# A two-branch graph layer: the first two row groups share their first chunks, and the last group orders its work by branch

## The edit

Groups 0 and 1 get a common order of 16 steps: for chunks 0, 1 and 2 the tile of group 0 and then that of group 1, then tiles 3 to 7 of group 0, then tiles 3 to 7 of group 1. Group 0 accumulates in two banks of the layer results, group 1 in the usual ones. Within a step h follows x2 directly, so h of chunk 0 is prepared before the last quarter of tile 0 is split. Statistics and moments become separate steps on VectorE, the first loads are issued in another order, and small inputs and weights load later.

The last group is taken out of the loop. Tiles 0 to 3 go as before; tiles 4 to 7 do all x2 products first and then all h products. The x2 layers run in hi/lo parts between the h products. The h layers run as float32 products in two halves of 256 columns, half 0 evicted by VectorE and half 1 by ScalarE, and the two halves of the output are stored from two queues.

```diff
-WARM = 9
+WARM = 10
+    PAIRED = 3
+    ORDER = ([(g, t) for t in range(PAIRED) for g in (0, 1)] + [(0, t) for t in range(PAIRED, TILES)]
+             + [(1, t) for t in range(PAIRED, TILES)])
+    SECOND = TILES + PAIRED
+        first_acc = layer_ps[1]
+        spare_ps = bank("spare_ps")
+        tail_merge_ps = [merge_ps[:, HALVES[0]], spare_ps[:, HALVES[1]]]
+        tail_layer_ps = [[layer_ps[0][H][:, HALVES[0]], layer_ps[1][X2][:, HALVES[1]]],
+                         [layer_ps[1][H][:, HALVES[0]], acc[X2][:, HALVES[1]]]]
...
# SyncE
+            load_x2(0)
+            for piece in pieces(0)[1:]:
+                load_piece(sp, 0, *piece)
+            for s in range(1, 2 * TILES):
+                if s >= RING:
+                    sp.wait_ge(adj_lo_done, s - RING + 1)
+                for piece in pieces(s):
+                    load_piece(sp, s, *piece)
+                for c in {1: (1,), 2: (2, 3), 4: (4, 5), 7: (6, 7)}.get(s, ()):
                     load_x(c)
+                if s < TILES:
+                    load_x2(s)
...
+            sp.wait_ge(y_done, GROUPS)
+            sp.dma_start(out_t[:, (GROUPS - 1) * ROWS:(GROUPS - 1) * ROWS + HALVES[0].stop],
+                         y_sb[:, HALVES[0]]).then_inc(res_in_y_out, 16)
...
# ScalarE
             split_x2(0)
-            for n, piece in enumerate(pieces(0)):
-                split_piece(0, *piece)
-                if n == 2:
-                    root_of_variance(0)
-            split_x2(1)
-            split_piece(1, *pieces(1)[0])
-            normalize(0)
-            split_piece(1, *pieces(1)[1])
-            split_h(0)
+            split_piece(0, *pieces(0)[0])
+            root_of_variance(0)
+            split_piece(0, *pieces(0)[1])
+            split_piece(0, *pieces(0)[2])
+            normalize(0)
+            split_h(0)
+            split_piece(0, *pieces(0)[3])
+            split_piece(1, *pieces(1)[0])
+            split_piece(1, *pieces(1)[1])
+            split_x2(1)
+            root_of_variance(1)
+            split_piece(2, *pieces(2)[0])
+            normalize(1)
+            split_h(1)
+            split_piece(2, *pieces(2)[1])
+            root_of_variance(2)
+            for s in range(3, 2 * TILES):
+                split_piece(s, *pieces(s)[0])
+                if s <= TILES:
+                    split_x2(s - 1)
+                    normalize(s - 1)
+                    split_h(s - 1)
...
+            for i in range(LAYERS):
+                act.wait_ge(tail_h_layer_done[1], i + 1)
+                act.activation(act_full[:, H, HALVES[1]], tail_layer_ps[i % 2][1], ACT.Relu,
+                               bias=layer_bias(i, H)).then_inc(tail_h_full_done[1], 1)
...
# TensorE
+            def first_aggregate(s):
+                g, t = ORDER[s]
+                banks, slot = (first_acc, acc)[g], s % RING
+                if g == 0:
+                    pe.wait_ge(x2_hi_done, t + 1)
+                    pe.wait_ge(x2_lo_done, t + 1)
+                for k, n, early in pieces(s):
+                    pe.wait_ge(*((adj_hi_done, s + 1) if early is None else (early_hi_done, early + 1)))
+                    add_blocks(X2, t, k, n, False, banks, slot)
+                    pe.wait_ge(*((adj_lo_done, s + 1) if early is None else (early_lo_done, early + 1)))
+                    mm = add_blocks(X2, t, k, n, True, banks, slot)
+                    if s == 0:
+                        fill()
...
+                if g == 0:
+                    pe.wait_ge(h_hi_done, t + 1)
+                    pe.wait_ge(h_lo_done, t + 1)
+                add_blocks(H, t, 0, KB_TILE, False, banks, slot)
+                add_blocks(H, t, 0, KB_TILE, True, banks, slot).then_inc(tile_used, 1)
...
+            for s in range(2 * TILES):
+                first_aggregate(s)
+                if s == SECOND + 1:
+                    pe.wait_ge(w_lo_done, 1)
+                if SECOND + 1 <= s < SECOND + 1 + LAYERS:
+                    layer(0, s - SECOND - 1)
+                if s == SECOND + 1 + LAYERS:
+                    merge(0)
...
+            def tail_x2_layer(i):
+                pe.wait_ge(tail_x2_lo_done, i + 1)
+                product(layer_ps[i % 2][X2][:, :], act_terms([(layer_mat(i, X2), X2)])).then_inc(tail_x2_layer_done, 1)
+
+            def tail_h_layer(i):
                 for half, cols in enumerate(HALVES):
+                    pe.wait_ge(tail_h_full_done[half], i + 1)
+                    pe.matmul(tail_layer_ps[i % 2][half], mat(w_raw, layer_mat(i, H)), act_full[:, H, cols],
+                              start=True, stop=True).then_inc(tail_h_layer_done[half], 1)
...
+            for t in range(RING, TILES):
+                add_blocks(H, t, 0, KB_TILE, False)
+                add_blocks(H, t, 0, KB_TILE, True).then_inc(tile_used, 1)
+                if t < TILES - 2:
+                    tail_x2_layer(t - RING)
+            tail_x2_layer(LAYERS - 1)
+            tail_h_layer(0)
+            tail_h_layer(1)
+            tail_x2_merge(0)
+            tail_h_layer(2)
+            tail_x2_merge(1)
+            for half, cols in enumerate(HALVES):
+                pe.wait_ge(tail_h_full_done[half], LAYERS + 1)
+                pe.matmul(tail_merge_ps[half], mat(w_raw, 2 * LAYERS), act_full[:, H, cols],
+                          start=False, stop=True).then_inc(merge_done, 1)
```

More of the change, by code:

```diff
@@ L134, in gnn_kernel @@
         act_full_done = sem("act_full_done")
-        last_layer_done = [sem("last_layer_done_x2"), sem("last_layer_done_h")]
-        last_full_done = sem("last_full_done")
+        tail_x2_full_done = sem("tail_x2_full_done")
+        tail_x2_hi_done = sem("tail_x2_hi_done")
+        tail_x2_lo_done = sem("tail_x2_lo_done")
+        tail_x2_layer_done = sem("tail_x2_layer_done")
+        tail_h_full_done = [sem("tail_h_full_done0"), sem("tail_h_full_done1")]
+        tail_h_layer_done = [sem("tail_h_layer_done0"), sem("tail_h_layer_done1")]
         y_done = sem("y_done")
@@ L163, in uses, with pieces, load_piece @@
             return g * (TILES // RING) + t // RING + 1
-        def pieces(t):
-            n = PIECES.get(t, 1)
-            return [(p * KB_TILE // n, KB_TILE // n, EARLY.index((t, p)) if p < n - 1 else None) for p in range(n)]
+        def pieces(s):
+            n = PIECES.get(s, 1)
+            return [(p * KB_TILE // n, KB_TILE // n, EARLY.index((s, p)) if p < n - 1 else None) for p in range(n)]
+        def load_piece(queue, s, k, n, early):
+            g, t = ORDER[s]
+            cols = slice(k * ROWS, (k + n) * ROWS)
+            queue.dma_start(adj_raw[:, s % RING, cols], adj_tiles[g, t, :, cols]).then_inc(
+                adj_landed[s % RING] if early is None else early_landed[early], 16)
         block = ctx.enter_context(nc.Block())
@@ L189, in load_x @@
                 sp.dma_start(x_raw[:, c % STAGE, :], x[:, c * CHUNK:(c + 1) * CHUNK]).then_inc(x_landed[c % STAGE], 16)
[L191 to L200, removed]
+            load_x2(0)
[7 more added lines that the diff above has]
+                for c in {1: (1,), 2: (2, 3), 4: (4, 5), 7: (6, 7)}.get(s, ()):
                     load_x(c)
-                if t == RING - 1:
+                if s < TILES:
+                    load_x2(s)
+                if s == TILES:
                     sp.dma_start(eps_sb[:, :], eps.to_broadcast([P, 2])).then_inc(small_landed, 16)
@@ L308, in _ @@
[L308 to L313, removed]
+                    load_residual(0)
+                    act.wait_ge(small_landed, 32)
+                    act.wait_ge(scale_done, 2)
+                    act.wait_ge(h_lo_done, TILES)
+                if s in (SECOND, SECOND + 1):
+                    take_aggregate(0, (X2, H)[s - SECOND], first_acc, SECOND)
@@ new lines, in _ @@
+                if s >= SECOND + 3:
+                    for b in (X2, H):
+                        take_layer(0, s - SECOND - 3, b)
+            for t in range(TILES):
+                split_tile(2, t)
+                if t == 0:
+                    for b in (X2, H):
+                        take_layer(0, LAYERS - 1, b)
+                if t == 1:
+                    act.wait_ge(act_lo_done, EVACS)
+                    for b in (X2, H):
+                        take_aggregate(1, b)
+                    store(0)
+                    load_residual(1)
+                if 3 <= t < 3 + LAYERS:
+                    for b in (X2, H):
+                        take_layer(1, t - 3, b)
@@ L314, in _, with group @@
+            store(1)
+            load_residual(2)
+            def group(g):
                 for t in range(TILES):
@@ L322, in _ @@
                 load_residual(g)
-            take_aggregate(GROUPS - 1, X2)
+            with act.Fori(3, GROUPS - 1) as g:
+                group(g)
+            group(GROUPS - 1)
+            act.wait_ge(acc_x2_done, GROUPS)
+            act.activation(act_full[:, X2, :], acc[X2][:, :], ACT.Copy,
```

(140 more changed lines are left out.)

65 lines of the change are left out of this document (27 added, 38 removed).

## The program it belongs to

```python
def conv(x, a, eps, W, b):
    ax = a @ x
    h = ax + (1.0 + eps[0]) * ax
    for i in range(3):
        h = relu(h @ W[i].T + b[i])
    return h
h = maximum(layernorm(x), 0)
out1 = conv(h, adj, eps1, W1, b1)
out2 = conv(x2, adj, eps2, W2, b2)
y = x + concatenate((out1, out2), axis=1) @ Wm.T + bm
```

## Where the time went without the edit

| | us |
|---|---|
| time, median of 3 runs (lowest to highest) | 417.67 (417.43 to 417.79) |
| time of the profiled execution | 417.25 |
| its span | 415.5 |
| TensorE busy | 406.4 (98%) |
| VectorE busy | 238.6 (57%) |
| ScalarE busy | 183.2 (44%) |
| DMA | 76.12 MB, mean 183 GB/s |
| granted TensorE clock | 9 tenths or more in all slices |

### One profiled run, no edit

One profiled execution on the slowest core, in us unless ns is written; L12 is line 12 of the kernel. 1 busy time (PEld: TensorE's weight loads), 2 busy tenths in 40 slices (PEclk: granted clock), 3 DMA queues, 4 the chain that ended last, 5 costly groups with the idle time before them and its releaser, 6 DMA issues.

```text
span 415.5 us, 4798 instructions
## 1 busy us (share of the span) xinstructions
PE 406.4 (98%) x1739; PEld 324.7 (78%) x1739; DVE 238.6 (57%) x309; ACT 183.2 (44%) x185; POOL 0.2 (0%) x4
## 2 busy tenths in 40 slices
PE   7989899999999999999999999999999999999997
PEld 3657778888888888888888888888888888888882
DVE  4879786754466727566085752675456572746403
ACT  4777792541633416353245514244163341636101
POOL 0000000000000000000000000000000000000000
PEclk9999999999999999999999999999999999999999
DMA  7997548348163562555455372834816356240100
GB/s 265 404 410 286 204 154 350 129 126 322 42 267 107 221 227 101 202 202 190 163 182 194 129 256 97 286 118 147 308 56 247 114 218 223 104 200 0 51 2 25
DMA packets 15127, 76.12 MB, mean 183 GB/s; under 512 B 1936, under 2 KB 2192, under 8 KB 7312
## 3 DMA queue, kind: packets, MB, share of 16 engines
q1 hardware_dynamic: 12384, 71.31, 46.6%
q10 hardware_dynamic: 2736, 4.72, 3.4%
HBM read 73.93 MB, written 2.10 MB: 183 GB/s over the span
## 4 chain that ended last, share of the span: by engine, by line
PE 86%; ACT 5%; DVE 5%; DMA 2%; SPq 1%; issue 0%; DVEq 0%; ACTq 0%
PE acc_h L480 38%; PE acc_x L480 37%; PE layer_ps L528 7%; ACT adj_hi L227 3%; PE merge_ps L528 2%; DVE adj_lo L369 2%; DMA adj_raw<-adj_tiles 2%; ACT act_full L249 1%; PE layer_ps L566 1%; DVE stats L382 1%; DVE feat_lo L412 1%; DVE mean_var L386 0%; SPq L198 0%; ACT feat_hi L232 0%; PE merge_ps L572 0%
## 5 line engine op out<-in xcount | busy, mean ns | idle before, releaser
L342 DVE TENSOR_TENSOR adj_lo<-adj_raw,adj_hi 128x2048 fp32r<-128x2048 f32 x56 | 127.6, 2289 | 71.6 <-ACT adj_hi L217 71.5
L217 ACT ACTIVATE adj_hi<-adj_raw 128x2048 fp32r<-128x2048 f32 x56 | 105.5, 1909 | 30.5 <-issue 30.4
L480 PE MATMUL acc_x<-adj_hi,feat_hi 128*128 128x512 f32 x256 | 101.9, 398 | 3.9 <-ACT adj_hi L227 2.9
L480 PE MATMUL acc_x<-adj_hi,feat_lo 128*128 128x512 f32 x256 | 100.3, 392 | 0.0
L480 PE MATMUL acc_h<-adj_hi,feat_hi 128*128 128x512 f32 x256 | 99.8, 390 | 0.4 <-DVE feat_lo L412 0.4
L480 PE MATMUL acc_h<-adj_hi,feat_lo 128*128 128x512 f32 x256 | 99.6, 389 | 0.0
L268 ACT ACTIVATE act_full<-layer_ps,bias 128x512 f32<-128x512 f32 x42 | 28.9, 689 | 102.7 <-PE layer_ps L528 102.5
L480 PE MATMUL acc_x<-adj_lo,feat_hi 128*128 128x512 f32 x256 | 70.5, 394 | 0.5 <-DVE adj_lo L369 0.3
L480 PE MATMUL acc_h<-adj_lo,feat_hi 128*128 128x512 f32 x256 | 68.6, 390 | 0.0
L480 PEld LDWEIGHTS acc_x<-adj_hi,feat_hi 128*128 128x128 f32 x256 | 48.5, 189 | 16.5 <-issue 3.9
L480 PEld LDWEIGHTS acc_x<-adj_lo,feat_hi 128*128 128x128 f32 x256 | 47.8, 189 | 12.8 <-DVE adj_lo L369 3.2
(11 more groups left out here) (50 smaller groups left out, 152.5 us busy)
## 6 DMA issues: line engine op xcount, KB each, us to landing
adj_raw<-adj_tiles SPq DMA_DIRECT2D x61, 1024.0 KB, 4.8
x_raw<-x SPq DMA_DIRECT2D x14, 256.0 KB, 8.2
adj_raw<-adj_tiles SPq DMA_DIRECT2D x4, 512.0 KB, 8.8
x_res<-x_t ACTq DMA_DIRECT2D x8, 256.0 KB, 3.7
y_t<-y_sb ACTq DMA_DIRECT2D x7, 256.0 KB, 2.6
adj_raw<-adj_tiles SPq DMA_DIRECT2D x4, 256.0 KB, 5.3
x_raw<-x ACTq DMA_DIRECT2D x2, 256.0 KB, 4.5
w_raw<-weights_t SPq DMA_DIRECT2D x1, 512.0 KB, 12.1
```

The lines of the kernel that those rows point to most:

```text
L217: act.activation(adj_hi[:, t % RING, :], adj_raw[:, t % RING, :], ACT.Copy).then_inc(adj_hi_done, 1)
L342: dve.tensor_tensor(adj_lo[:, t % RING, :], adj_raw[:, t % RING, :], adj_hi[:, t % RING, :], ALU.subtract).then_inc(adj_lo_done, 1)
L480: mm = pe.matmul(acc[b][:, :], feat[:, b, kb * P:(kb + 1) * P], rows, start=(kb == 0 and not lo_tile and feat is feat_hi), stop=(kb == KBS ...
```

## On the chip

Change in run time: -1.1%.

| | before | after |
|---|---|---|
| time, median (lowest to highest), us | 417.68 (417.43 to 417.79) | 412.91 (412.15 to 413.52) |
| ratio, 95% interval | | 0.9888 (0.9875 to 0.9902) |
| time of the profiled execution, us | 417.25 | 413.45 |
| its span, us | 415.5 | 411.6 |
| start of the first aggregation product, us | 6.24 | 8.54 |

The four runs after spread over 1.4 us, those before over 0.4 us.

The account below looks back on a forecast made before the run. The prediction took TensorE to bound the kernel, with 388.6 us of products and 9.8 us lost. From 417.67 us it subtracted 5.1 for the head and 1.1 for the tail: 411.5 us, range 409.6 to 413.8.

Parts of the forecast that it names:

- The bound: Whole kernel: TensorE limits it, with 349.4 us of aggregation products and 39.2 us of layer products, together 388.6 us.
- 9.8 us of waits and fills: Kernel before, aggregation stream: time lost beyond 388.6 us of products, 4.3 us by 15.97 us and 5.6 us after.
- almost no wait from there: Head, after the first 24 products at about 16 us: TensorE hardly waits, removing 5.1 of 5.6 us.
- The term for the head: Start of the kernel: pairing tiles on chunks 0 to 2 removes 5.1 us of TensorE's waits.
- the first 24 products end no earlier than before, at about 16 us: Head: normalising chunk 0 ahead of tile 0's last piece should leave the first 24 products ending at about 16 us.
- The tail: Last group: 2.5 us gained by h halves, shorter first eviction and two-queue store, minus 1.4 us for x2 layers: 1.1 us.
- 1.35 was forecast: Last group's h chain: as two overlapping column halves, a layer takes 1.35 us in place of 1.97.
- the prediction's terms add up to 2.2: Last group, after aggregation: 1.9 us from h layers in column halves and 0.3 us from the shorter first eviction.
- The two x2 layer sets: Last group: x2 layers as hi/lo products between h aggregations put 1.4 us on TensorE's path.
- The term that failed is the store: End of the kernel: issuing the last store from two queues gains 0.3 us.
- The strongest way to the other side: Head: normalisation before piece 3 and longer unrolled stretches cost TensorE 7 us more waiting, about 418.5 us; slower given 0.03.

## Review

### Why the prediction was right, and where its sum was not

The prediction was 411.5 us in a range of 409.6 to 413.8, faster. Measured were 412.91 us against 417.68, ratio 0.9888 (0.9875 to 0.9902). Direction and mechanism were right; the gain was 4.8 us where 6.2 were forecast.

**The main cause of the gain is that groups 0 and 1 share chunks 0 to 2.** Group 0 is the first of eight groups of rows, and its chunks of features are prepared while it runs. Before, TensorE waited for tiles and features until group 0 was done: from 20 to 30 us it got through 33 products. Now each of the first three prepared chunks carries two tiles of products, 10.9 us of work in place of 5.46, and 46 products fit in the same stretch, with no wait after 18 us. With the sharing alone taken out of the changed kernel it took 422.59 us, 9.7 us more: TensorE then stood idle for 5.74 us before chunk 2, whose x2 low part was begun at 30.2 us without the sharing and at 30.1 us with it. The preparation was not faster in the changed kernel; TensorE had work to cover it. The new order of loads and preparation without the sharing is a loss: it took 5.9 us more than the old head with the same tail (422.59 against 416.65 us). The 9.7 us are therefore the price of the sharing within an order made for it; against the old head the sharing and the new order together gain 3.7 us (416.65 to 412.91). The prediction did not see that part.

**The bound was right.** The prediction took 227 ns a product from the chain, 388.6 us for the stream, and 9.8 us of waits and fills behind the first product. After, 384.3 us lie between 17.94 and 402.26 us. By the same rates the 1,512 aggregation products in them need 344.0 us (2.73 us for twelve) and the layer and merge products 40.6 us: the stream has no gap left. So the prediction's "almost no wait from there" was right.

**The term for the head was too large: 5.1 us forecast, 3.8 in the trace.** The trace is of a longer execution (413.45 us against a median of 412.91), so how much of the gap holds for the others is open. The step that failed was "the first 24 products end no earlier than before, at about 16 us"; they ended at 17.94. The load of the first quarter of the first tile moved behind x on ScalarE's queue; the quarter was split at 7.76 us instead of 5.32, so the first product came at 8.54 us instead of 6.24. While TensorE stood idle for 3.41 us its granted clock fell to 0.50, the lower level of 1.2 GHz, and stayed there to about 14.5 us, with products 0.43 us apart; in the kernel before they were that far apart only to about 9.5 us. By the Trainium skill, page "TensorE: Matmul & The Clock Gate", section "What's actually happening", the gate sets the array's clock by how busy it has lately been and passes half the pulses when it is idle; the trace agrees in both levels, 0.43 and 0.23 us a product. A third reason is the new order itself: chunk 0 is normalised ahead of the last quarter of the first tile. With the clock kept up, or with the first piece split early, TensorE waited for the low part of that quarter (ready at 13.50 and 13.71 us), and 3.3 us of products came behind it, so that 24 products end at about 17 us and not 16.

**Yet neither the late load nor the clock decides the time.** With 18 filling products (products without use that keep TensorE busy at the start) in place of 10 the clock stayed at 1.00 and the 24 products ended at 16.88 us, but the aggregation ended only 0.18 us earlier and the kernel took 413.20 us. With the loads issued as before they ended at 17.08 us, the aggregation 0.02 us later than in the changed kernel, and the time was 412.60. In both, TensorE gave nearly all of it back to the low parts of the tiles of the fourth and fifth steps, the first of them ready at 30.0 and 30.2 us. In the changed kernel these two were ready 0.4 and 0.2 us before TensorE came to them, and that was all there was to gain. The tile of the fourth step waits for ScalarE, which stood idle for 3.60 us for the variance of chunks 2 and 3. With that square root moved behind the tile's split, and the loads as before, the low part was ready at 28.15 us, and the next one, at 35.58 us, was waited for instead: the aggregation ended at 401.94 us, 0.3 us earlier than in the changed kernel, and the time of 412.81 us is not told apart from its. VectorE, busy for 9.83 us of 10 from 30 to 50 us, is the second limit, just behind TensorE. So 16 us for the first 24 products would have brought little even if it had come true.

**The tail: 1.1 us forecast, 0.8 us with the tail changed alone, about 0.1 us in the trace of the changed kernel.** With the old head and the new tail the kernel took 416.65 us against 417.45 (ratio 0.9979, 0.9970 to 0.9989). A layer of h in halves took 1.27 and 1.30 us from one eviction's start to the next, where 1.35 was forecast; from the end of the aggregation to the last addition it was 6.13 us against 8.44, a gain of 2.3 where the prediction's terms add up to 2.2. The two x2 layer sets cost 1.40 us on TensorE, as forecast. The term that failed is the store: I counted 0.3 us gained, and the stretch behind the last addition grew from 2.4 to 3.2 us. It is 2.3 us with the old head and the same two queues, and again 3.2 with the new head and one queue, so the queues are not the cause. What in the new head's program makes the last store of ScalarE land after 2.8 us in place of 1.9 stays open. One lead, read from the traces and not tested, covers at most about half of it: with the new head the last packet of this store comes 0.3 to 0.5 us behind the others, right after an 8 KB packet of an instruction queue. Open too is the spread of 1.4 us between executions of the changed kernel: only one trace of it was read.

**The strongest way to the other side** was a wait of 7 us from normalisation ahead of the fourth piece and from longer unrolled stretches. It did not come: normalisation finished at 11.69 us and the fourth piece's low part at 13.68, and TensorE, at the lower clock, reached that piece at 13.51 us with the high part and waited for nothing. That was in part luck: with the clock kept up TensorE came sooner and waited 0.60 us for the same piece.

### What to carry to other kernels

Where a first stage prepares operands at almost the pace at which they are used, look for a second consumer of the same operands and let it share them while the pipeline fills: the preparation need not become faster. Removing one wait in such a head is worth only the slack to the next engine's limit, so read when each operand is ready and when it is needed over several steps before pricing a repair by the wait alone. Price a new order without the sharing as well; here it would have lost 5.9 us against the old head.

### What the runs showed of the hardware

- The store of the last half output, 128 KB from ScalarE's queue, took 1.9 us from issue to landing with the old head, 2.8 us in all five kernels with the new head and two queues, and 2.7 us with the new head and one. In those five its last packet comes 0.3 to 0.5 us late, behind an 8 KB packet of an instruction queue. This was not expected, and the rest is not explained.
- An idle stretch can cost twice: 5.74 us of waiting was followed by products 0.43 us apart at a granted clock of 0.52 over the next 5 us, where others start 0.23 us apart.
- The granted clock is recorded as 1.00 from 8 to 10 us of the kernel before although its products start 0.43 us apart (8.54, 8.97 us); the same holds in all traces for the filling products, 0.43 us apart from 1.6 to 4.2 us. By the Trainium skill, page "TensorE: Matmul & The Clock Gate", section "What's actually happening", the array starts out at the lower level, and the spacing agrees with that; at the start of a trace the spacing says more than the clock's column.
